# A graph network on one core: segment tables built once by scans, a broadcast in pieces, and stages without a barrier

### Which function is being tuned?

```python
h = relu(layernorm(x))                                    # first network ("update")
msg = relu(concat(h[src], edge_attr) @ W_msg + b_msg)
counts = segment_sum(ones, dst)
mean_msg = segment_sum(msg, dst) / maximum(counts, 1)
u = layernorm(concat(h, mean_msg) @ W_upd + b_upd) * gamma + beta
x1 = x + relu(u + h)
h = relu(layernorm(x1)) @ Wemb                            # second network ("attention")
for l in range(3):
    Q, K, V = h @ Wq[l] + bq[l], h @ Wk[l] + bk[l], h @ Wv[l] + bv[l]
    s = exp(clip(sum_per_head(K[src] * Q[dst]) / sqrt(16), -5, 5))
    attn = segment_sum(V[src] * s, dst) / (segment_sum(s, dst) + 1e-6)
    h = layernorm(h + attn @ Wo[l] + bo[l]) * ln1_g[l] + ln1_b[l]
    h = layernorm(h + relu(h @ W1[l] + b1[l]) @ W2[l] + b2[l]) * ln2_g[l] + ln2_b[l]
return x1 + h
```

### What does the change do?

The sorted destinations are laid out over 128 partitions x 100 slots, and two scans over them, with carries between partitions through two transposes on TensorE, give for each slot the last slot of its segment (`ln_place`, the row in the table) and the reciprocal of the segment's size (`ln_share`). They replace the count scan, the reciprocal and three of the four small transfers of each chunk, and the lookups of destinations; those of sources now go one a step. `same` is built in five pieces from five broadcasts instead of one. The transfers of the attention's weights are spread over the steps, the folding of biases moves into the update, and the barrier is replaced by waits for single tiles and buffers (the buffers of the dense net have memory of their own for this). In the update, edges are gathered two steps sooner and VectorE's `join` comes before the first `scales_of`; in the attention, GpSimd issues a step's gathers before its `rescale`. The diff, cut:

```diff
-        TABLES_AT = 6
+        FOLD_AT = EC - 3
         u_place = {key: r for r, key in enumerate(u_order)}
         m_begun = {u_place["slot", c] - U_LAG: c for c in range(EC)}
+        piece_at = {u_place["slot", k * EC // PIECES] - U_LAG - 2: k for k in range(PIECES)}
+        weights_at = u_place["slot", 4]
+        rows_at = U_STEPS + 7
+        LINE_AT = 3
...
             def share_in(v):
                 c = m_begun.get(v)
                 if c is not None:
-                    sp.wait_ge(m["inv_out"], 16 * (c + 1))
+                    if c == 0:
+                        sp.wait_ge(line_out, 32)
                     if c >= 2:
                         sp.wait_ge(m["mean"], c - 1)
-                    sp.dma_start(m_share[c % 2][:, :], share_tab[c].partition_broadcast(P)).then_inc(m["inv_in"], 16)
+                    sp.dma_start(m_share[c % 2][:, :], share_line[c * TILE:(c + 1) * TILE].partition_broadcast(P)
+                                 ).then_inc(m["inv_in"], 16)
+
+            def load_places(v):
+                if v == LINE_AT + 6:
+                    sp.wait_ge(line_step, 13)
+                    sp.dma_start(place_line.rearrange("(p t) -> p t", p=P), ln_place[:, :]).then_inc(line_out, 16)
+                    sp.dma_start(share_line.rearrange("(p t) -> p t", p=P), ln_share[:, :]).then_inc(line_out, 16)
+                elif v == LINE_AT + 8:
+                    sp.wait_ge(line_out, 32)
+                    sp.dma_start(dst_place[:, :, :], place_line.rearrange("(c p j) -> p c j", p=P, j=R)
+                                 ).then_inc(place_loaded, 16)
...
             sp.wait_ge(dst_col_ready, 2)
-            sp.dma_start(dst_line[0:EROWS].rearrange("(c p j) -> p c j", p=P, j=R),
+            sp.dma_start(dst_line[R:R + EROWS].rearrange("(c p j) -> p c j", p=P, j=R),
                          dst_s[:, :, :]).then_inc(dst_line_out, 16)
...
-            sp.wait_ge(dst_line_out, 32)
-            sp.dma_start(dst_sorted[:, :], dst_line[0:EROWS].partition_broadcast(P)).then_inc(dst_line_in, 16)
-            sp.dma_start(dst_next[:, :, :], dst_line[1:EROWS + 1].rearrange("(c p j) -> p c j", p=P, j=R)
+            sp.dma_start(dst_line[0:R].unsqueeze(0), ending[0:1, :]).then_inc(dst_line_out, 16)
+            sp.dma_start(dst_line[R + EROWS:EROWS + 2 * R].unsqueeze(0), ending[0:1, :]).then_inc(dst_line_out, 16)
+            sp.wait_ge(dst_line_out, 48)
+            for k, at in enumerate((R, R + 1, R - 1)):
+                sp.dma_start(ln_d[:, k, :], dst_line[at:at + EROWS].rearrange("(p t) -> p t", p=P)
+                             ).then_inc(line_in, 16)
+            sp.dma_start(dst_piece[:, 1:PIECE + 1], dst_line[R:R + PIECE].partition_broadcast(P)
                          ).then_inc(dst_line_in, 16)
...
+            sp.dma_start(dst_next[:, :, :], dst_line[R + 1:R + EROWS + 1].rearrange("(c p j) -> p c j", p=P, j=R)
+                         ).then_inc(dst_line_in, 16)
+
+            def load_piece(v):
+                k = piece_at.get(v)
+                if k:
+                    sp.wait_ge(tables_ready, 2 + k)
+                    sp.dma_start(dst_piece[:, :], dst_line[R + k * PIECE - 1:R + (k + 1) * PIECE
+                                                              ].partition_broadcast(P)).then_inc(dst_line_in, 16)
...
-            for v in range(U_STEPS + U_DRAIN):
-                load_x(v + AHEAD)
-                count_out(v - 2)
-                count_in(v - 3)
-                share_out(v - 5)
-                share_in(v - 6)
-                store_x1(v - 7)
-                store_h(v - 12)
-            for q in range(4):
-                sp.wait_ge(n_stored[q], stores_before(0, q))
-                sp.wait_ge(h_landed[q], h_stores(U_STEPS, q))
-            sp.sem_inc(u["stored"], 1)
...
-                    if r >= 8:
+                    if r < 8:
+                        sp.wait_ge(u["result"], U_STEPS)
+                    else:
                         sp.wait_ge(f["normed"], r - 7)
                     if l:
                         w = place_of["dense", l - 1, n]
                         sp.wait_ge(n_stored[w % 4], stores_before(w + 1, w % 4))
+                    else:
+                        w = u_place["node", n]
+                        sp.wait_ge(h_landed[w % 4], h_stores(w + 1, w % 4))
                     sp.dma_start(flat(n_in[r % 8]), rows_of(tabs[l], "dense", n)).then_inc(n_loaded[r % 8], 16)
+
+            for v in range(U_STEPS + U_DRAIN):
+                load_x(v + AHEAD)
+                load_places(v)
+                share_in(v - 5)
+                load_piece(v + 12)
+                load_weight(v - weights_at)
+                store_x1(v - 7)
+                store_h(v - 12)
+                if rows_at <= v < rows_at + AHEAD:
+                    load_rows(v - rows_at)
...
             for v in range(STEPS + DRAIN):
                 load_rows(v + AHEAD)
+                if v == 2:
+                    for q in range(4):
+                        sp.wait_ge(n_stored[q], stores_before(0, q))
+                        sp.wait_ge(h_landed[q], h_stores(U_STEPS, q))
+                    sp.sem_inc(u["stored"], 1)
...
-            resolved, lookups = 0, 2 * EC * R
+            resolved, lookups = 0, EC * R
             for v in range(U_STEPS + U_DRAIN):
                 add_beta(v - 3)
                 for part in range(R):
-                    gather_edges(v + 4 - part, part)
+                    gather_edges(v + 6 - part, part)
                 for part in range(R):
                     gather_x(v - part, part)
-                while resolved < lookups and resolved < 2 * (v - 2):
+                while resolved < lookups and resolved < v - 2:
                     resolve(resolved)
                     resolved += 1
-
-            wait_alone(pool, u["stored"], 1, pool_passed)
...
             for v in range(-5, STEPS + DRAIN):
-                rescale(v - 7)
                 for part in range(R):
                     gather_rows(v + 4 - part, part)
+                rescale(v - 7)
...
+            def turn_lines(v):
+                if v == LINE_AT + 1:
+                    pe.wait_ge(line_step, 6)
+                    pe.transpose(ps[0:1, 6, 0:P], ln_s[:, 0, 0:1], ident[:, :])
+                    pe.transpose(ps[0:1, 6, P:2 * P], ln_s[:, 1, T - 1:T], ident[:, :]).then_inc(line_turned, 1)
+                elif v == LINE_AT + 3:
+                    pe.wait_ge(line_step, 9)
+                    for k in range(2):
+                        tr = pe.transpose(ps[:, 6, 2 * P + k:2 * P + k + 1], ln_row[0:1, k, :], ident[0:1, 0:1])
+                    tr.then_inc(line_turned, 1)
+
+            def fold_biases(v):
+                if m_begun.get(v) == FOLD_AT:
+                    pe.wait_ge(weights_loaded, 16 * (5 + 4 * L))
+                    for l in range(L):
...
+                    mm.then_inc(folds_made, 1)
+
             pe.wait_ge(centered, 3)
             for v in range(U_STEPS + U_DRAIN):
                 turn_x(v - 3)
                 turn_message(v - 3)
                 project_update(v - 4)
                 project_message(v - 4)
+                fold_biases(v - 4)
+                turn_lines(v)
                 embed(v - 10)
                 turn_x1(v - 9)
 
-            pe.wait_ge(u["stored"], 1)
-            pe.wait_ge(weights_loaded, 16 * (5 + 4 * L))
...
-            pe.wait_ge(folded_ready, 1)
...
-            act.wait_ge(u["stored"], 1)
             act.wait_ge(folded_ready, 1)
...
-            def make_tables():
-                dve.wait_ge(dst_line_in, 32)
...
-                dve.tensor_tensor(same[:, 1:EROWS], dst_sorted[:, 1:EROWS], dst_sorted[:, 0:EROWS - 1],
-                                  ALU.is_equal).then_inc(tables_ready, 1)
-                dve.wait_ge(tables_ready, 3)
+            def build_same(v):
+                k = piece_at.get(v)
+                if k is None:
+                    return
+                dve.wait_ge(dst_line_in, 16 * (k + 2))
+                if k == 0:
...
+                at = k * PIECE
+                first = 0 if k else 1
+                dve.tensor_tensor(same[:, at + first:at + PIECE], dst_piece[:, 1 + first:PIECE + 1],
+                                  dst_piece[:, first:PIECE], ALU.is_equal).then_inc(tables_ready, 1)
+                dve.wait_ge(tables_ready, 3 + k)
...
-            def count_edges(v):
-                c = m_begun.get(v)
-                if c is not None:
...
-                    dve.tensor_tensor_scan(m_den[q][:, :], same_of(c), ones[:, :], begin(c, m_den, q), ALU.mult,
-                                           ALU.add).then_inc(m["den"], 1)
+            def line_tables(v):
...
+
+                if v == LINE_AT:
+                    dve.wait_ge(line_in, 48)
+                    step(dve.tensor_tensor(ln_v[:, 0, :], ln_d[:, 0, :], ln_d[:, 1, :], ALU.is_equal))
+                    step(dve.tensor_tensor(ln_v[:, 1, :], ln_d[:, 0, :], ln_d[:, 2, :], ALU.is_equal))
```

(165 more changed lines are left out.)

93 lines of the change are left out of this document (20 added, 73 removed).

### What does the profiler show before the change?

How to read it: one execution, slowest core, us unless ns; L and a number is a source line. 1 busy time by engine, 2 the same in 40 slices (tenths; PEclk the granted TensorE clock), 3 DMA queues, 4 the chain that set the end, 5 groups by cost and what they waited for, 6 DMA issues and landing times.

```text
span 3559.6 us, 62755 instructions
## 1 busy us (share of the span) xinstructions
PE 3034.6 (85%) x16611; PEld 2173.9 (61%) x16611; DVE 2884.0 (81%) x7971; ACT 2552.3 (72%) x5795; POOL 2521.2 (71%) x2181
## 2 busy tenths in 40 slices
PE   7946778778778899999999999999998999999930
PEld 2324555555556667777777677777776666766620
DVE  8848999999998568888887788888888999999930
ACT  1536777777778778888888788888887777777720
POOL 2647888888861277887875878778757777878566
PEclk9978999999999999999999999999999999999965
DMA  2043444444443333333333333333335544545432
GB/s 83 1 139 102 129 127 125 130 128 129 131 125 109 116 105 113 107 114 112 106 109 111 116 106 114 113 106 115 107 111 154 145 145 142 152 143 151 134 105 80
DMA packets 276780, 417.48 MB, mean 117 GB/s; under 512 B 93923, under 2 KB 99059, under 8 KB 276197
## 3 DMA queue, kind: packets, MB, share of 16 engines
q1 hardware_dynamic: 234852, 349.17, 31.5%
q0 software_dynamic: 41600, 64.54, 7.2%
HBM read 244.12 MB, written 170.76 MB: 117 GB/s over the span
## 4 chain that ended last, share of the span: by engine, by line
DVE 26%; PE 26%; issue 16%; POOL 13%; ACT 8%; DMA 7%; SPq 3%; DVEq 0%; POOLq 0%; ACTq 0%
PE ps L1014 8%; DVE x_bn L319 6%; POOL n_out L747 4%; POOL n_scaled L742 3%; PE ps L1029 3%; PE ps L1028 3%; DVE x_sum L1456 3%; DVE n_norm L1707 3%; PE ps L991 2%; DMA dst_rows<-h_tab,dst_place 2%; DVE n_bn L319 2%; DVE x_out L1472 2%; DVE x_sum L1466 2%; POOL src_rows L731 2%; SPq L573 2%
## 5 line engine op out<-in xcount | busy, mean ns | idle before, releaser
L742 POOL TENSOR_TENSOR n_scaled<-n_norm,g_rows 128x512 f32<-128x512 f32 x369 | 481.2, 1304 | 352.6 <-DVE n_norm L1707 349.2
L1014 PE MATMUL ps<-n_T,w 128*128 128x512 f32 x1476 | 701.9, 598 | 11.3 <-ACT n_relu L1253 11.1
L1230 ACT ACTIVATE n_norm<-n_in,n_sh,n_rs 128x128 f32<-128x128 f32 x1476 | 604.0, 482 | 0.0
L747 POOL TENSOR_TENSOR n_out<-n_scaled,c_rows 128x512 f32<-128x512 f32 x369 | 530.7, 1438 | 102.0 <-POOL n_scaled L742 102.0
L1028 PE MATMUL ps<-w,n_relu 128*128 128x128 f32 x2952 | 570.8, 275 | 0.0
L1029 PE MATMUL ps<-w,n_relu 128*128 128x128 f32 x2952 | 570.7, 275 | 0.0
L1253 ACT ACTIVATE n_relu<-ps,folded 128x512 f32<-128x512 f32 x738 | 462.1, 678 | 94.8 <-PE ps L1014 93.4
L1707 DVE TENSOR_SCALAR n_norm<-ps,n_bn,n_rs 128x128 f32<-128x128 f32 x1476 | 504.0, 403 | 13.5
L1028 PEld LDWEIGHTS ps<-w,n_relu 128*128 128x128 f32 x2952 | 445.8, 191 | 106.4 <-issue 106.4
L1014 PEld LDWEIGHTS ps<-n_T,w 128*128 128x128 f32 x1476 | 270.5, 192 | 313.2 <-issue 312.5
L1029 PEld LDWEIGHTS ps<-w,n_relu 128*128 128x128 f32 x2952 | 448.2, 192 | 0.0
(11 more groups left out here) (186 smaller groups left out, 6887.6 us busy)
## 6 DMA issues: line engine op xcount, KB each, us to landing
n_in<-h_tab SPq DMA_DIRECT2D x294, 256.0 KB, 2.8
h_tab<-n_out SPq DMA_DIRECT2D x246, 256.0 KB, 3.2
x_tab<-x_out SPq DMA_DIRECT2D x123, 256.0 KB, 3.7
h_tab<-h_out SPq DMA_DIRECT2D x123, 256.0 KB, 3.1
n_add<-x_tab SPq DMA_DIRECT2D x123, 256.0 KB, 2.9
x_in<-in_x SPq DMA_DIRECT2D x97, 256.0 KB, 2.7
out<-n_out SPq DMA_DIRECT2D x97, 256.0 KB, 2.8
e_rinv<-inv_tab SPq DMA_DIRECT2D x600, 32.0 KB
```

The lines of the kernel that those rows point to most:

```text
L742: pool.tensor_tensor(out=n_scaled[q][:, :, :], in0=n_norm2[q][:, :, :], in1=wide(g2_rows[:, l, :]), op=ALU.mult).then_inc(f["scaled"], 1)
L747: ins = pool.tensor_tensor(out=n_out[q][:, :, :], in0=n_scaled[q][:, :, :], in1=wide(c_rows[:, l, :]), op=ALU.add)
L1014: mm = pe.matmul(bank(1 + k), w1[:, l, k * P:(k + 1) * P], n_T[r % 4][:, :], start=True, stop=True)
L1230: ins = act.activation(n_norm[r % 4][:, j, :], n_in[r % 8][:, j, :], ACT.Identity, bias=n_sh[q][:, j:j + 1], scale=n_rs[q][:, j:j + 1])
```

### What were the times without the change?

| | before |
|---|---|
| median of 3 runs | 3563.77 us (3560.34 to 3568.41) |
| profiled execution | 3561.34 us, span 3559.6 us |
| busy share of the span | PE 85%, DVE 81%, ACT 72%, POOL 71% |
| granted TensorE clock, mean | 0.952 |
| windows of 300 to 1000 us (update), DVE and POOL | 90% and 82% busy |
| windows of 1400 to 2700 us (first two attention layers), PE | 98% busy |

### Faster or slower?

Change in run time: -4.2%.

The kernel after takes 3411.3 us (median of 4 runs, 3408.9 to 3414.0) beside 3562.1 us before (4 runs, 3556.6 to 3568.4): a ratio of 0.9576, 95% interval 0.9557 to 0.9596, or 151 us less. The span of its profiled execution is 3407.2 us, 152.4 us shorter than before.

The account below looks back on a forecast made before the run. The prediction took VectorE to bound the update and TensorE the attention. Its terms summed as 3564 - 37 - 45 - 17 + 4 - 15 - 8 = 3446 us, 8 times in 10 between 3405 and 3495.

Parts of the forecast that it names:

- VectorE sets the pace; GpSimd has slack: Update: VectorE, busy 271 of 300 us, was said to set the pace; GpSimd, busy 246, to have some slack.
- The count scan, 37 us: Update: dropping 25 scans of 1.35 us saves about 34 us, some 37 with the small reciprocals.
- The wait of the join, 45 us out of 66: Update: running the join during ScalarE's square root recovers 45 of about 66 us of VectorE waiting.
- The start, 17 us less 4 for the line tables: Start: less broadcast and no weights ahead of x give back 17 of 22.2 us; line tables add about 4.
- The end of the update, 15 us: Update's end: barrier and folding hold VectorE 13.4 + 5.7 us; 15 expected back, the last tiles' drain remaining.
- The attention, 8 us: Attention: gathers issued ahead of the rescale save 8 us, out of the 2% that TensorE is idle.
- The way to a slower kernel: GpSimd or TensorE paces the update; late rescale costs TensorE 2% of 2,200 us; about 3583 us; slower given 0.04.

### Why was the prediction right, and where its steps were wrong?

The kernel took 3411 us, where 3446 had been predicted with a range of 3405 to 3495. Direction and range held, close to the range's lower end; several steps behind them did not.

**The main cause.** In the update, four steps (a period) took 31.0 us before, because two engines each needed that long. VectorE needed it with a wait of half a microsecond a step for ScalarE's square root. GpSimd needed it with three gathers, two table lookups and an add a step, and no pause between them. The change shortens both: the join (the add and ReLU that end a tile) moves into the wait, and the lookups of destinations go. Made alone in the kernel before, the early join gave 10 us, and leaving out the destination lookups gave 6 us. Both together gave 100 of the 151 us, and the period fell to 27.5 us, as in the full change. From the first to the last `x_out` each part alone saved 4.2 us of 900.0, and both together 98.2. Taken away from the kernel after, the early join cost 67 us, and with the lookups put back it cost 92. TensorE's clock is no rival here: from 400 to 700 us its mean granted clock was 1.00 with the pair of edits and 0.97 in the kernel after, with the same period of 27.52 us. In all, 34.8 of the 152.4 us between the profiled executions lie ahead of the first `x_out`, 85.5 from there to the last, 10.0 at the update's end and 22.1 in the attention.

**"VectorE sets the pace; GpSimd has slack": this step failed.** It was read from busy shares, 271 against 246 of 300 us. But GpSimd's pauses were the fixed 0.16 to 0.30 us between its calls, which no other engine's work could fill; with them it was full. The halved lookups were named only as relief for GpSimd's slack, and no time was put against them, though they were half of the main effect.

**The count scan, 37 us: it was counted on the path, and there it brought nothing.** The kernel before with the early join and half of the lookups still has the scan, and its period was 27.52 us; the kernel after has no scan, and 27.52 us as well. VectorE was busy for 26.8 us of the period in both, and GpSimd had no pause in it in either. What the scan had taken shows at least in part as longer calls: from 400 to 700 us `x_sh` took 436 ns on average instead of 357, and `m_norm` 438 instead of 357. Where GpSimd had room, the removal did show. With few lookups and the late join the period was 31.0 us with the scan and 29.8 us without it; those two kernels differ in some more edits, and putting the scan alone back was not tried.

**The wait of the join, 45 us out of 66: the mechanism was right, its condition was not.** It pays only once GpSimd is shorter too. The forecast of 37 + 45 = 82 us came near the 85.5 us by which the update's stretch from first to last `x_out` shrank, but that was luck. The pair of edits, of which one had no term at all, gave 98.2 us there (900.0 to 801.8), and 12.7 us went back. Nearly all of these lie in the four periods in which a later piece of the table `same` is built: they took 29.8 to 30.8 us instead of 27.5. A piece takes VectorE 2.8 us, and a gather that began beside one took 3.44 us instead of 0.96.

**The start, 17 us less 4 for the line tables: too small.** The first `x_out` comes 34.8 us sooner. Part of this is only moved: the table, 13.5 us, was built ahead of the first `x_out` before, and its pieces come behind it now. Less the 12.7 us of above, 22 us are left. The stand of 22.2 us for x went in full. The line tables' 15 calls took VectorE 5.5 us in all, and the first of them waited 1.1 us for its data. No run took a part of the start by itself, so what made it 22 us rather than 13 is open.

**The end of the update, 15 us: it was 10.** VectorE's two waits of 13.4 and 5.7 us became 2.6 and 7.9 us. The barrier went; what remained is ScalarE's order, in which the last copies of the update stand ahead of the first square root of the attention. This is read from the traces; no run tried it alone.

**The attention, 8 us: too small.** It became 22.1 us shorter. With the rescale put back ahead of the gathers, the kernel was slower by 24 us in the median and 16 us in the profiled execution, 12.8 us of it in this stretch, and TensorE waited 41.0 us for gathered rows again instead of 3.0. The sum of idle time, 2% of the stage, was right as a bound; that most of it hung on one order of calls was to be read from the waits, not from the busy share. The other 9 us are open. The stretch was 5 to 8 us shorter also in the three kernels in which only the update had been edited (2186.6 to 2189.5 us instead of 2194.1), two of which gather other rows there.

**The way to a slower kernel did not come, though its first half was close.** It had the update paced by GpSimd's chain, and GpSimd's chain was indeed full, but the change shortened that one too. Its other half was that gathers ahead of the rescale would hold back stores and loads; TensorE's busy time in the attention rose instead, from 586.7 us in 600 to 589.0.

Open: how much of the 100 us is due to the shorter calls of both engines once they meet at other moments. That they hold each other up is seen from ends that coincide; no run here took GpSimd's add away, and none changed the operands of `x_sh`. So the 31.0 us that VectorE needed, with 2.4 us of stretched calls in it, is not a length of its own.

### What carries over to other kernels?

Before crediting a saving to the engine with the highest busy share, add up the other engines' steps with their fixed gaps: an engine that never waits for anyone is full, whatever its share. Where two engines fill the same period, an edit of one of them shows almost nothing (10 and 6 us here), and the pair shows the gain (100 us). Try such parts together, and take them out of the full change one by one. A call that does not need the result an engine is waiting for is best placed inside that wait. An issue that feeds another engine is best placed ahead of a call that itself waits.

### What did the hardware show that was not expected?

- VectorE and GpSimd stretch each other's calls. `x_sh` on 128x4 numbers took 0.16 us in the median and up to 1.84 us before (1.55 after), and every such call over 0.4 us ended within 0.05 us of the end of a GpSimd add (71 calls from 300 to 1150 us before, 38 from 300 to 1050 us after). A gather's issue on GpSimd, 0.94 us undisturbed, took 1.42 us when it began 0.1 us after the start of a VectorE call of 0.69 us with two SBUF operands, 1.93 us beside a scan of 1.28 us, and 3.44 us beside a comparison of 2.81 us:

```profile
389.37 3.44 POOL L686 DMA_INDIRECT m_src<-in_x,src_idx  x1 [0.16 <-issue]
```

- The stretched time wanders. When GpSimd got room in the kernel before, `x_sh` fell back to 0.165 us, but the count scan grew from 1.27 to 2.08 us and `m_mean` from 0.66 to 1.50 us, and the period stayed at 31.0 us.
